# Attention batches of an AdaLN block: ScalarE's side jobs placed between single exponentials, and TensorE turning heads before it weighs V

**Trace summary.** The page is one execution under the profiler, slowest core; times in us unless marked ns, Lnnn a source line. Parts: engine busy times, 40 slices in busy tenths (PEclk is TensorE's granted clock), DMA queues, the critical chain, the costliest instruction groups (busy, mean ns, idle before and its releaser), DMA issues.

```text
span 398.5 us, 9031 instructions
## 1 busy us (share of the span) xinstructions
PE 363.5 (91%) x2401; PEld 278.5 (70%) x2401; DVE 329.2 (83%) x1117; ACT 301.0 (76%) x557; POOL 196.9 (49%) x330
## 2 busy tenths in 40 slices
PE   8698889798888979899899999999999999999993
PEld 7465666576666657566668787887878878788881
DVE  4758979787897979789957889898898898888884
ACT  2356776767768676876688888997888888898883
POOL 5567888878888887878600222122122122121213
PEclk9759999999999999999999999999999999999997
DMA  8910111121111111110032000330013200320000
GB/s 241 354 57 2 54 54 53 53 53 53 26 39 41 53 53 53 53 52 3 2 127 89 0 0 3 107 108 26 0 23 114 103 0 0 109 105 28 0 0 27
DMA packets 18919, 23.07 MB, mean 58 GB/s; under 512 B 1192, under 2 KB 15536, under 8 KB 17872
## 3 DMA queue, kind: packets, MB, share of 16 engines
q1 hardware_dynamic: 18896, 22.80, 17.5%
HBM read 21.68 MB, written 1.11 MB: 57 GB/s over the span
## 4 chain that ended last, share of the span: by engine, by line
PE 50%; DVE 4%; ACT 3%; issue 2%; POOL 0%; DVEq 0%; ACTq 0%; POOLq 0%
PE bank L1229 21%; PE bank L1217 20%; PE bank L1015 5%; PE bank L1137 2%; DVE squares L609 1%; ACT probs L917 1%; PE bank L1107 1%; DVE h_lo L805 1%; PE bank L1085 1%; DVE z L682 1%; DVE h_hi_rest L800 1%; DVE band L830 0%; ACT z L978 0%; ACT L962 0%; ACT squares L926 0%
## 5 line engine op out<-in xcount | busy, mean ns | idle before, releaser
L460 POOL TENSOR_SCALAR w<-z,z_max 128x256 f32<-128x256 f32 x256 | 133.7, 535 | 41.2 <-issue 29.7
L682 DVE CUSTOM_DVE_ANT_0 z<-bank,band 128x256 f32<-128x256 f32 x256 | 95.7, 418 | 26.9 <-issue 20.4
L978 ACT ACTIVATE z<-bank,cols,w_scale 128x512 f32<-128x512 f32 x128 | 99.5, 778 | 23.3 <-PE bank L1217 22.8
L917 ACT ACTIVATE probs<-bank 128x512 f32<-128x512 f32 x128 | 72.8, 595 | 39.3 <-PE bank L1015 38.2
L498 POOL TENSOR_TENSOR band<-band 128x512 f32<-128x512 f32 x24 | 32.8, 1365 | 108.5 <-DVE band L830 108.5
L1015 PE MATMUL bank<-ident,w 128*128 128x128 f32 x512 | 73.7, 287 | 0.6 <-ACT probs L917 0.6
L1015 PEld LDWEIGHTS bank<-ident,w 128*128 128x128 f32 x512 | 56.8, 144 | 19.7 <-issue 14.3
L805 DVE TENSOR_TENSOR h_lo<-z,qk_parts 128x512 fp32r<-128x512 f32 x64 | 43.7, 691 | 19.2 <-ACT qk_parts L985 18.2
L805 DVE TENSOR_TENSOR h_lo<-z,h_hi_rest 128x512 fp32r<-128x512 f32 x64 | 55.9, 907 | 2.1 <-ACT h_hi_rest L985 1.3
L1137 PE MATMUL bank<-probs,v_wide 128*32 128x256 f32 x512 | 35.1, 392 | 18.3 <-ACT probs L917 9.5
L1217 PE MATMUL bank<-stack,w_hi 128*128 128x512 f32 (+1 forms) x128 | 51.7, 404 | 0.1
(11 more groups left out here) (136 smaller groups left out, 606.3 us busy)
## 6 DMA issues: line engine op xcount, KB each, us to landing
probs<-mask_rows SPq DMA_DIRECT2D x8, 1024.0 KB, 4.6
w_raw<-in_w_v_dram SPq DMA_DIRECT2D x16, 256.0 KB, 2.9
band<-in_rel_ext_dram SPq DMA_DIRECT2D x4, 768.0 KB, 8.4
w_t<-in_w_in_hid_dram SPq DMA_DIRECT2D x8, 256.0 KB, 2.7
w_t<-in_w_hid_out_dram SPq DMA_DIRECT2D x8, 256.0 KB, 3.1
x_sb<-in_x_dram SPq DMA_DIRECT2D x1, 896.0 KB, 6.9
out_dram<-x_sb SPq DMA_DIRECT2D x3, 256.0 KB, 2.3
wmod_sb<-in_wmod_dram SPq DMA_DIRECT2D x1, 384.0 KB, 3.5
```

The costliest lines, as they stand in the source:

```text
L460: sub = pool.tensor_scalar(w[:, h % WR, qt, :], z[:, h % ZR, qt, :], -1.0, z_max[:, h % ZR, qt:qt + 1], ALU.mult, ALU.add)
L682: last = dve.tensor_tensor_reduce(z[:, h % ZR, qt, :], score_bank[h % SB][:, qt * S:(qt + 1) * S], band[:, h, last_key:last_key + S][:, :: ...
L917: act.activation(probs[:, slot, :, :], turned_bank[h % 2][:, :].rearrange("p (k q) -> p k q", k=QT), ACT.Exp, scale=-1.0).then_inc(s_p, 1)
L978: act.activation(hidden[:, t % HR, :], bank[t % 2][:, :], ACT.Silu, bias=cols[:, C_B1 + t:C_B1 + t + 1], scale=w_scale[:, e, t % HC:t % HC ...
```

**Starting point.**

| what | us |
|---|---|
| time, median of 3 runs (lowest to highest) | 402.64 (400.46 to 402.73) |
| time of the profiled execution | 400.28 |
| span of the profiled execution | 398.5 |
| TensorE matmul busy | 363.5 (91%) |
| VectorE busy | 329.2 (83%) |
| ScalarE busy | 301.0 (76%) |
| GpSimd busy | 196.9 (49%) |

**Task.**

```python
mod = (_silu(L0_c) @ L0_wmod).reshape(8, 6, 1, -1)
sa, ca, ga, sb, cb, gb = (mod[:, i] for i in range(6))
ga = (2 * (ga >= 0) - 1) * jnp.maximum(jnp.abs(ga), 0.25)       # gb alike
h = _layernorm(x) * (1 + ca) + sa
# attention
scores = jnp.einsum('bhqd,bhkd->bhqk', Q, K) / math.sqrt(D_K) + rel_bias_matrix
out = jnp.einsum('bhqk,bhkd->bhqd', jax.nn.softmax(scores, axis=-1), V)
x = x + ga * (out.transpose(0, 2, 1, 3).reshape(B, S, 128) @ Wo.T + bo)
# experts, on h = _layernorm(x) * (1 + cb) + sb
for i in range(8):
    W1 = _wn(w1_v[i], w1_g[i])      # v / norm of its row * g
    h1 = (xf * mask) @ W1.T + b1[i]
    W2 = _wn(w2_v[i], w2_g[i])
    out = out + mask * ((h1 * jax.nn.sigmoid(h1)) @ W2.T + b2[i])
```

**Change tried.** TensorE: in a step of two heads the turns of w now stand ahead of the weighing of V, and the next batch's q and k projection is issued at head 7 instead of 9. ScalarE: its side jobs move from behind exponentials in lumps to places one by one, most of them ahead of an exponential: the two halves of the qk split are taken apart (heads 9 and 11 instead of both at 10), qk is evacuated ahead of head 8's, the four squares of w1 go to heads 0, 4, 4 and 6 (before: 5, 5, 6, 6), the square of w2 goes to head 12 (before: 7). What reads the squares moves with them: GpSimd's square root from head 8 to 13, VectorE's scales from heads 11 and 13 to 14 and 15. In the last batch the first steps of the experts' front move by one head.

```diff
--- before.py
+++ after.py
@@ -466,7 +466,7 @@
                     pool.wait_ge(s_gsq, 1)
                     pool.tensor_tensor(gate_norm[:, 1:2], gate_norm[:, 0:1], half[0:E, 0:1],
                                        ALU.pow).then_inc(s_gnorm, 1)
-                if h == 8:
+                if h == 13:
                     pool.wait_ge(s_sq, (b + 1) * (HC + 1))
                     at_least(pool, s_ns, 3 * b)
                     pool.tensor_tensor(norm[:, 0:HC + 1], norm_sq[:, 0:HC + 1], half[:, 0:HC + 1],
@@ -739,14 +739,14 @@
                     last.then_inc(s_v, 1)
                 if nxt and h == 6:
                     make_h_t(b + 1)
-                if own and h == 11:
+                if own and h == 14:
 
                     dve.wait_ge(s_nrm, b + 1)
                     dve.tensor_scalar(norm_scale[:, 0, 0:HC + 1], norm[:, 0:HC + 1], NORM_EPS, None,
                                       ALU.max).then_inc(s_ns, 1)
                     dve.wait_ge(s_ns, 3 * b + 1)
                     dve.reciprocal(norm_scale[:, 1, 0:HC + 1], norm_scale[:, 0, 0:HC + 1]).then_inc(s_ns, 1)
-                if own and h == 13:
+                if own and h == 15:
                     dve.wait_ge(s_ns, 3 * b + 2)
                     e = bass.ds(b, 1)
                     dve.tensor_tensor(w_scale[:, e, 0:HC], norm_scale[:, 1, 0:HC].unsqueeze(1),
@@ -778,15 +778,15 @@
                         front_stats(0)
                     if h == 2:
                         front_mean_var(0)
-                    if h == 8:
+                    if h == 9:
                         dve.wait_ge(s_sq, B * (HC + 1))
                         front_normed(0)
                     if h == 7:
                         dve.wait_ge(s_gate_ps, 1)
                         dve.tensor_copy(gate_t[:, :], front_bank[:, 0:E]).then_inc(s_gate, 1)
-                    if h == 10:
+                    if h == 11:
                         front_h2(0)
-                    if h == 12:
+                    if h == 13:
                         front_lo(0)
                 if not own and h < 3:
                     front_gates(0, h)
@@ -869,13 +869,13 @@
                 act.activation(qk[:, 1, :], front_bank[:, S:2 * S], ACT.Identity,
                                bias=cols[:, C_BK:C_BK + 1]).then_inc(s_qk, 1)
 
-            def split_hi(b):
-
-                at_least(act, s_rep_ps, QUADS * b)
-                act.wait_ge(s_qk, 2 * (b + 1))
-                for i in range(2):
-                    half_p = slice(i * P // 2, (i + 1) * P // 2)
-                    act.activation(qk_parts[half_p, i, :, :], qk[half_p, :, :], ACT.Copy).then_inc(s_hi, 1)
+            def split_hi(b, i):
+
+                if i == 0:
+                    at_least(act, s_rep_ps, QUADS * b)
+                    act.wait_ge(s_qk, 2 * (b + 1))
+                half_p = slice(i * P // 2, (i + 1) * P // 2)
+                act.activation(qk_parts[half_p, i, :, :], qk[half_p, :, :], ACT.Copy).then_inc(s_hi, 1)
 
             def evacuate_stack(b, g):
 
@@ -886,7 +886,8 @@
 
             act.wait_ge(s_bq, 1)
             evacuate_qk(0)
-            split_hi(0)
+            for i in range(2):
+                split_hi(0, i)
             evacuate_stack(0, 0)
 
             def front_mask(g):
@@ -899,14 +900,60 @@
                 act.wait_ge(s_h2, g + 1)
                 act.activation(x_hi[:, bass.ds(g, 1), :], h2_t[:, :].unsqueeze(1), ACT.Copy).then_inc(s_xhi, 1)
 
+            def square_w1(b, k):
+
+                if k == 0:
+                    act.wait_ge(s_exp_w, 32 * (b + 1))
+                    at_least(act, s_nrm, b)
+                act.activation(squares[:, k * D:(k + 1) * D], w1_raw[:, k, :],
+                               ACT.Square, accum_out=norm_sq[:, k:k + 1]).then_inc(s_sq, 1)
+
+            def evacuate_values(b, h):
+
+                pair = b * PAIRS + (h - 4) // 8 - 1
+                act.wait_ge(s_pv, 2 * (pair + 1))
+                at_least(act, s_oT, pair)
+                act.activation(o_sb[:, :], pv_bank[:, :], ACT.Copy).then_inc(s_o, 1)
+
+            def before_exp(b, h, own, prev, nxt):
+
+                if own and h == 0:
+                    evacuate_stack(b, 1)
+                    square_w1(b, 0)
+                if own and h == 2:
+                    evacuate_stack(b, 2)
+                if own and h == 4:
+                    square_w1(b, 1)
+                    square_w1(b, 2)
+                if prev and h == 4:
+                    evacuate_values(b, h)
+                if own and h == 6:
+                    square_w1(b, 3)
+                if nxt and h == 8:
+                    evacuate_qk(b + 1)
+                if prev and h == 10:
+
+                    act.wait_ge(s_aT_ps, b)
+                    act.activation(attn_t[:, :], tail_bank[:, 0:S], ACT.Identity,
+                                   bias=cols[:, C_BV:C_BV + 1]).then_inc(s_aT, 1)
+                if prev and h == 12:
+
+                    act.wait_ge(s_y, b)
+                    act.wait_ge(s_mod, 12)
+                    row = bass.ds(b - 1, 1)
+                    act.activation(gated_t[:, :], tail_bank[:, S:2 * S], ACT.Identity, bias=ga_col[:, 1, row],
+                                   scale=ga_col[:, 0, row]).then_inc(s_yg, 1)
+                if own and h == (12 if nxt else 8):
+                    act.wait_ge(s_sq, (HC + 1) * b + HC)
+                    act.activation(squares[:, :], w2_raw[:, :], ACT.Square,
+                                   accum_out=norm_sq[:, HC:HC + 1]).then_inc(s_sq, 1)
+                if own and h == 12:
+                    evacuate_values(b, h)
+                if nxt and h == 14:
+                    evacuate_stack(b + 1, 0)
+
             def head_step(b, h, own, prev, nxt):
-                if own and h in (0, 2):
-                    evacuate_stack(b, 1 + h // 2)
-                if (prev and h == 4) or (own and h == 12):
-                    pair = b * PAIRS + (h - 4) // 8 - 1
-                    act.wait_ge(s_pv, 2 * (pair + 1))
-                    at_least(act, s_oT, pair)
-                    act.activation(o_sb[:, :], pv_bank[:, :], ACT.Copy).then_inc(s_o, 1)
+                before_exp(b, h, own, prev, nxt)
                 if (own and h >= 4) or (prev and h < 4):
                     n = b * H + h - 4
                     slot = (h - 4) % PR
@@ -917,45 +964,17 @@
                     act.activation(probs[:, slot, :, :],
                                    turned_bank[h % 2][:, :].rearrange("p (k q) -> p k q", k=QT),
                                    ACT.Exp, scale=-1.0).then_inc(s_p, 1)
-                if own and h in (5, 6):
-
-                    if h == 5:
-                        act.wait_ge(s_exp_w, 32 * (b + 1))
-                        at_least(act, s_nrm, b)
-                    for k in ((0, 1), (2, 3))[h - 5]:
-                        act.activation(squares[:, k * D:(k + 1) * D], w1_raw[:, k, :],
-                                       ACT.Square, accum_out=norm_sq[:, k:k + 1]).then_inc(s_sq, 1)
-                if own and h == 7:
-                    act.wait_ge(s_sq, (HC + 1) * b + HC)
-                    act.activation(squares[:, :], w2_raw[:, :], ACT.Square,
-                                   accum_out=norm_sq[:, HC:HC + 1]).then_inc(s_sq, 1)
                 if own and h == 7:
 
                     act.wait_ge(s_exp_t, 32 * (b + 1))
                     act.activation(w1_hi[:, bass.ds(b, 1), :], w1_t[:, :].unsqueeze(1), ACT.Copy).then_inc(s_w1h, 1)
-                if own and h == 12:
+                if nxt and h in (9, 11):
+                    split_hi(b + 1, (h - 9) // 2)
+                if own and h == 13:
                     act.activation(w2_hi[:, bass.ds(b, 1), :, :], w2_t[:, :, :].unsqueeze(1),
                                    ACT.Copy).then_inc(s_w2h, 1)
-                if prev and h == 9:
-
-                    act.wait_ge(s_aT_ps, b)
-                    act.activation(attn_t[:, :], tail_bank[:, 0:S], ACT.Identity,
-                                   bias=cols[:, C_BV:C_BV + 1]).then_inc(s_aT, 1)
-                if prev and h == 11:
-
-                    act.wait_ge(s_y, b)
-                    act.wait_ge(s_mod, 12)
-                    row = bass.ds(b - 1, 1)
-                    act.activation(gated_t[:, :], tail_bank[:, S:2 * S], ACT.Identity, bias=ga_col[:, 1, row],
-                                   scale=ga_col[:, 0, row]).then_inc(s_yg, 1)
-                if nxt and h == 9:
-                    evacuate_qk(b + 1)
-                if nxt and h == 10:
-                    split_hi(b + 1)
-                if nxt and h == 14:
-                    evacuate_stack(b + 1, 0)
                 if own and not nxt:
-                    if h == 11:
+                    if h == 12:
                         front_hi(0)
                 if not own and h == 3:
 
@@ -1144,10 +1163,10 @@
 
                 if own:
                     score_pair(b, p)
```

(8 more changed lines are left out.)

**Estimate beforehand.** Handing over between engines, none full, sets the attention batches' pace. Per batch 1.4 us less 0.2 for o_sb and 0.2 for norms leaves 1.0; over 8 batches, 402.64 less 8 is 394.6 us, range 389.5 to 400.5.

**Outcome.** Slower: a run takes 2.4% more time than it did.

The changed kernel takes 412.0 us (411.37 to 412.29, 4 runs) against 402.69 us (4 runs) for the kernel before: a ratio of 1.024, with a 95% interval of 1.020 to 1.028. It is slower. The prediction was 394.6 us.

What follows compares the result with a forecast made beforehand.

Steps and rivals of the forecast that it cites:

- the price of the norms: Attention batches: norms computed on GpSimd one head ahead of VectorE's use, taken for 0.2 us of waiting a batch.
- The wait on attn filled by turns and projection: Fifth pair of heads: turns and projection fill TensorE's 1.19 us wait; next scores at about 119.3 us, 1.4 us a batch.
- The wait of the weighing on the late exponential: ScalarE's 1.27 us qk split is taken apart, so the next weighing's wait goes and the gain isn't lost again.
- The later evacuation of o_sb: Where o_sb is evacuated, the weighing comes 1.09 us later, the exponentials behind it too; counted 0.2 us a batch.
- the way in which the prediction saw the kernel end slower: Two exponentials behind o_sb 1.09 us late twice a batch, TensorE waiting: 17 us against 11 saved; slower by over 1% 0.08.
- VectorE as the next bound: Attention batches, 118 to 142 us: VectorE, 20.20 of 24 us busy, also bounds the gain soon.
- The prediction's other terms: Per attention batch: 1.4 us gained at the fifth pair, 0.2 us lost by the later weighing at o_sb's evacuation.

**Why the prediction was wrong.**

**The main cause.** The change is slower because it moved the square root of the weight norms on GpSimd to head 13 and VectorE's use of it to head 14, ahead of z of head 15. VectorE waited 1.18 us for the root, that is all of the root's 1.17 us, then worked 0.74 us on the norms, with z of head 15 behind both in its queue, and TensorE then stood idle for 2.12 us ahead of the next batch's first scores. With this chain alone put back to its old place the changed kernel took 396.4 us instead of 412.0 us; with nothing but VectorE's maximum and reciprocal of the norms moved behind z of head 15 it took 398.1 us. The kernel before took 402.3 us beside these two.

**The step that failed: the price of the norms.** The prediction put GpSimd's root one head ahead of VectorE's use at 0.2 us of waiting a batch. It names no duration for the root, and does not say what else stands in VectorE's queue behind the norms. In the trace of before, GpSimd runs about one head behind VectorE. The first line is VectorE's last part of z of head 9; the others are GpSimd's w of head 8 and the root behind it:

```profile
118.25 0.42 DVE L682 CUSTOM_DVE_ANT_0 z<-bank,band 128x256 f32<-128x256 f32 x1
118.15 1.48 POOL L460 TENSOR_SCALAR w<-z,z_max 128x256 f32<-128x256 f32 x2 [0.30 <-issue]
119.61 1.16 POOL L472 TENSOR_TENSOR norm<-norm_sq,half 128x5 f32<-128x5 f32 x1
```

VectorE is through with z of head 9 at about 118.7 us, and the root behind w of head 8 ends at 120.8 us. So one head of distance could not hide a root of 1.16 us, since VectorE makes a z in about 0.77 us (two of 0.42 us, overlapping, with their maxima) and GpSimd takes 0.94 to 1.48 us for a w. Measured, the chain cost 1.38 us in a steady batch (23.58 against 22.20 us), and it brought two falls of TensorE's clock, to 1.2 GHz, behind the idle stretch, which cost 1.81 and 1.55 us. In all the chain was worth 15.6 us. The prediction had 1.6 us for it (0.2 us, 8 times).

**The wait on attn filled by turns and projection: right in kind, smaller in size.** The prediction let the turns and the next batch's projection fill the 1.19 us in which TensorE waited for VectorE's attn, and counted 1.4 us a batch. From the scores of the fourth pair to those of the sixth it took 6.47 us before and 5.80 us after, 0.67 us less. The working let the moved projection add 0.8 us ahead of the fifth pair's scores, although its row has 1.03 us; from the end of turning o_sb to those scores it took about 1.2 us, with a wait of 0.18 us for h_t. It also left out the turn of attn, which still stands ahead of the sixth pair's scores with 0.37 us. In the kernel with the turns first and the projection left at its place the same step took 5.73 us, so the turns alone give this gain, and the moved projection shows none beyond it. A further part is only shifted, since turning o_sb comes later in the batch by a longer wait for v_wide.

**The wait of the weighing on the late exponential: gone, as said, and worth more than said.** By the prediction, taking the two halves of ScalarE's qk split apart removes the wait of the next weighing, and it only wanted the gain not to be lost again there. In the kernel before:

```profile
124.23 1.07 PE L1137 MATMUL bank<-probs,v_wide 128*32 128x256 f32 x16 [1.17 <-ACT probs L917]
```

This wait vanished, and the step from the seventh to the eighth pair's scores went from 4.15 to 3.17 us. With the norms' chain in its old place it is 3.70 us. With the turns put first alone, and the split still in one lump of 1.27 us, it is 3.94 us, with 0.68 us of waiting in front of a turn. The other 0.24 us, down to 3.70 us, came with ScalarE's new places and the earlier projection together; what the split alone gave was not tested.

**The later evacuation of o_sb: mis-sized too, but small.** The prediction counted 0.2 us a batch for the weighing, and so o_sb and the exponentials behind it, coming later. Weighing behind the turns also makes VectorE's copy into v_wide late, since that copy waits for the weighing, and the step from the third pair to the fourth grew from 3.07 to 3.57 us, 0.5 us. It was also the way in which the prediction saw the kernel end slower, at 408 us. That did not happen: the kernel before with the turns put first, and nothing else, took 398.4 us, 1.0% less than before.

**VectorE as the next bound: not reached.** The prediction said that VectorE would soon bound the gain. It was busy 20.42 of 24 us in the stretch from 118 to 142 us, against 20.20 us before. What held the batch was a dependence through GpSimd, not the sum of VectorE's work.

**What would have come out.** Without the chain, the gains and losses together were 0.73 us a batch (22.93 to 22.20), and the kernel took 396.4 us, inside the predicted range of 389.5 to 400.5 us. The prediction's other terms make 1.2 us a batch, so they were too hopeful by about 0.5 us; it was the one term for the norms that carried the time to the other side. Of the 6.0 us, the turns put first gave 3.9 us by themselves; the rest was not parted further.

**Costs do not add.** Moved alone in the kernel before, the chain cost 0.62 us a batch, and the kernel took 409.6 us, 7.3 us more than the kernel before. VectorE waited 0.18 us for the root and came to z of head 15 0.64 us late. Together with the rest of the change the chain cost 1.38 us a batch, VectorE waited 1.18 us, and z came 1.92 us late. The rest of the change had removed waits of VectorE just ahead of it (0.69 and 0.20 us for TensorE), and these had given GpSimd the time for the root.

**What to carry to other kernels.**

When a change moves a producer and its consumer in two in-order queues, read the lag between the two engines from the timeline, and the producer's own duration, before pricing the wait; a side job of 5 columns took longer on GpSimd (1.17 us) than a head's w at its fastest (0.94 us). Then ask what stands behind the waiting instruction in its queue: here nobody needed the scales soon, but z of head 15 stood behind them, and moving the consumer behind z brought back 13.9 us with one number. Price the moved piece against the changed schedule, since a gain elsewhere takes away the slack that had hidden it.

**What the runs showed of the hardware.**

In the changed kernel, an idle stretch of 2.1 us on TensorE was at two of seven turns of a batch followed by a granted clock of 0.50, which lasted about 3.5 us and cost 1.55 and 1.81 us; at the other five an idle stretch of the same length was followed by full clock. With the norms' chain moved alone, one idle stretch of 2.17 us, ahead of a weighing in the last batch, was followed by 0.50 as well, while its waits of 0.75 to 1.51 us were not. What decides is open: no run here varied it. The root of 128x5 elements took a median of 1.16 to 1.17 us on GpSimd (one in the last batch of the changed kernel 1.62 us), and the next w began 1.15 us behind its start; against that stand 0.94 us for the subtraction of 128x512 elements in two instructions.
